# One memory layer and six transformer layers on one core: a shorter pipeline at the hand-over, and cleared buffers awaited before the stream starts

### What is the reference?

```python
def _forward(hidden, ...):                 # the memory layer, its end
    ...
    retrieved = jnp.concatenate(outs, axis=1)
    out = retrieved @ Wo.T
    out = out * jax.lax.rsqrt(jnp.mean(out * out, -1, keepdims=True) + EPS) * norm_g
    gate = hidden @ gW.T + gb
    return out * gate

def _L0_ffn_ref(x, ...):                   # 6 layers, 16 heads of 64, windows of 32
    for i in range(DEPTH):
        x = attn_layer(shift_tokens(x), Wqkv[i], q_scale[i], k_scale[i], Wo[i]) + x
        x = ffn_layer(shift_tokens(x), ln_g[i], ln_b[i], W1[i], b1[i], W2[i], b2[i]) + x
    return x

x = L0_attn_hidden
x = x + _layernorm(_L0_attn_ref(_layernorm(x, axis=-1), ...), axis=-1)
x = x + _layernorm(_L0_ffn_ref(_layernorm(x, axis=-1), ...), axis=-1)
return x
```

### Which lines change?

Three things change. First, in the output stage's loop VectorE scales `mid`(i-1) at the end of iteration i, right after centring it, where it scaled `mid`(i-2) in the middle; the placing copies move from group i-4 to i-3, the transposes from i-3 to i-2, and the loops get one iteration shorter. Second, all 72 bias matmuls run in iteration 1 and signal once. Third, in the stream TensorE, ScalarE and GpSimd wait for all six cleared buffers before their first tile, and the two large ones are cleared first. No arithmetic changes.

```diff
@@ -591,7 +591,7 @@
                     free(l, ("variance_logged", n - 4), ("attn_in_sbuf", n - 3), ("k_in_sbuf", n - 2), ("values_in_sbuf", n - 1))
                     project(n, par, 2, R2, "values_made")
 
-            pe.wait_ge(s["buffers_cleared"], 4)
+            pe.wait_ge(s["buffers_cleared"], 6)
             drive(pe, body)
 
         @block.scalar
@@ -642,8 +642,6 @@
                     act.activation(halves(queries_t[:, :, :]), banks(R0[:, :]), ACT.Copy).then_inc(s["q_in_sbuf"], 1)
                 if here(n, l):
                     rnorm(n, l, k_clamped, "k_sums_clamped", k_log, "k_logged", k_rnorm, "k_normed", "k_rnorm_ready")
-                if l is None and n == 1:
-                    act.wait_ge(s["buffers_cleared"], 6)
                 if here(n - 1, l):
                     wait(act, "k_transposed", n - 1, l)
                     wait(act, "scores_made", n - 2, l)
@@ -667,17 +665,17 @@
                     act.activation(centred_squares[:, :], b7[:, 0:P], ACT.Square).then_inc(s["mid_squared"], 1)
 
             act.preload_act_table_set(LN_EXP)
-            act.wait_ge(s["buffers_cleared"], 4)
+            act.wait_ge(s["buffers_cleared"], 6)
             drive(act, body)
 
         @block.vector
         def _(dve):
+            dve.memset(keys_t[:, :, :, :], 0.0).then_inc(s["buffers_cleared"], 1)
+            dve.memset(values_ring[:, :, :], 0.0).then_inc(s["buffers_cleared"], 1)
             dve.memset(q_sums[:, :, 1:2], 1e-24).then_inc(s["buffers_cleared"], 1)
             dve.memset(k_sums[:, :, 1:2], 1e-24).then_inc(s["buffers_cleared"], 1)
             dve.memset(eps[:, :], 1e-5).then_inc(s["buffers_cleared"], 1)
             dve.memset(norm_shift[:, :], 0.5 * SHIFT * float(np.log(2.0))).then_inc(s["buffers_cleared"], 1)
-            dve.memset(keys_t[:, :, :, :], 0.0).then_inc(s["buffers_cleared"], 1)
-            dve.memset(values_ring[:, :, :], 0.0).then_inc(s["buffers_cleared"], 1)
             dve.wait_ge(s["buffers_cleared"], 6)
             dve.sem_inc(s["keys_cleared"], 16)
             dve.sem_inc(s["w1_in"], 16)
@@ -799,7 +797,7 @@
                     wait(pool, "q_sin", n, l)
                     pool.tensor_tensor(Q4(normed_q[:, :]), Q4(normed_q[:, :]), table(par, 0), ALU.mult).then_inc(s["q_cos"], 1)
 
-            pool.wait_ge(s["buffers_cleared"], 4)
+            pool.wait_ge(s["buffers_cleared"], 6)
             pool.sem_inc(s["x_ready"], NW)
             drive(pool, body)
 
@@ -1581,7 +1579,7 @@
             pe.wait_ge(o_in, 16 * 7)
             pe.wait_ge(s["weights_ready"], 3)
             pe.wait_ge(s["ones_ready"], 1)
-            for i in range(GROUPS + 3):
+            for i in range(GROUPS + 2):
                 g = i
                 if g < GROUPS:
                     if g >= 2:
@@ -1602,16 +1600,15 @@
                             mm = pe.matmul(OUT[g % 2][d, j * DIM:(j + 1) * DIM], RT[d, w * WIN:(w + 1) * WIN], woT[d, :],
                                            start=True, stop=True)
                     mm.then_inc(s["out_made"], 1)
-                l = g - 1
-                if 0 <= l < LAYERS:
-                    if l == 0:
-                        pe.wait_ge(T["w1_all_in"], 16)
-                        pe.wait_ge(T["s_in"], 16 * 6)
-                    for c in range(NC1):
-                        mm = pe.matmul(BIAS[:, l * NC1 + c:l * NC1 + c + 1], w1[:, l, c * P:(c + 1) * P], lnb[:, l:l + 1],
-                                       start=True, stop=True)
+                if g == 1:
+                    pe.wait_ge(T["w1_all_in"], 16)
+                    pe.wait_ge(T["s_in"], 16 * 6)
+                    for l in range(LAYERS):
+                        for c in range(NC1):
+                            mm = pe.matmul(BIAS[:, l * NC1 + c:l * NC1 + c + 1], w1[:, l, c * P:(c + 1) * P], lnb[:, l:l + 1],
+                                           start=True, stop=True)
                     mm.then_inc(s["biases_made"], 1)
-                g = i - 3
+                g = i - 2
                 if g >= 0:
                     if g >= 2:
                         pe.wait_ge(s["upper_placed"], g - 1)
@@ -1652,7 +1649,7 @@
             act.preload_act_table_set(LN_EXP)
             act.wait_ge(s["eps_ready"], 2)
             begin(0)
-            for i in range(GROUPS + 4):
+            for i in range(GROUPS + 3):
                 if i < GROUPS:
                     act.wait_ge(s["gated_centred"], i + 1)
                     squared(gated[i % 2], gated_unused, gated_var, i, "gated_squared")
@@ -1663,7 +1660,7 @@
                     act.wait_ge(s["mid_centred"], i)
                     squared(mid[(i - 1) % 2], mid_unused, mid_var, i - 1, "mid_squared")
                     rstd(mid_var, mid_log, mid_scale, i - 1, "mid_squared", "mid_logged", "mid_rstd", mid_eps)
-                g = i - 4
+                g = i - 3
                 if 0 <= g < GROUPS:
                     act.wait_ge(s["transposed"], g + 1)
                     dst = XS[64:128, :, g * G * WIN + 1:(g + 1) * G * WIN + 1].rearrange("p b (w i) -> p w b i", w=G)
@@ -1686,7 +1683,7 @@
                         pool.tensor_scalar(qv[:, :, c, 0:HALF], qv[:, :, c, 0:HALF], -1.0, None, ALU.mult)
                 if 2 <= g:
                     l = g - 2
-                    pool.wait_ge(s["biases_made"], l + 1)
+                    pool.wait_ge(s["biases_made"], 1)
                     pool.tensor_scalar(w1[:, l, :], w1[:, l, :], lng[:, l:l + 1], None, ALU.mult).then_inc(s["w1_scaled"], 1)
             pool.wait_ge(s["w1_scaled"], 1)
             pool.tensor_copy(T["w1_now"][:, :], w1[:, 0, :])
@@ -1730,14 +1727,7 @@
                     dve.tensor_reduce(out_squares[:, g, :], w3(squares[r]), AX.X, ALU.add).then_inc(s["out_summed"], 1)
                 if g == 0:
                     masks()
-                g = i - 2
-                if 0 <= g < GROUPS:
-                    if g >= 2:
-                        dve.wait_ge(s["transposed"], g - 1)
-                    dve.wait_ge(s["mid_rstd"], g + 1)
-                    dve.scalar_tensor_tensor(out=w3(mid_normed[g % 2]), in0=w3(mid[g % 2]), scalar=-1.0, in1=bc(mid_scale, g),
-                                             op0=ALU.mult, op1=ALU.mult).then_inc(s["mid_made"], 1)
-                g = i - 4
+                g = i - 3
                 if 0 <= g < GROUPS:
                     dve.wait_ge(s["transposed"], g + 1)
                     dst = XS[0:64, :, g * G * WIN:(g + 1) * G * WIN].rearrange("p b (w i) -> p w b i", w=G)
@@ -1759,7 +1749,14 @@
                     dve.wait_ge(s["x_summed"], g + 1)
                     dve.scalar_tensor_tensor(out=w3(mid[g % 2]), in0=bc(mid_sum, g), scalar=1.0 / DIM, in1=w3(xg(g)),
                                              op0=ALU.mult, op1=ALU.subtract).then_inc(s["mid_centred"], 1)
-            dve.wait_ge(s["biases_made"], LAYERS)
+                g = i - 1
+                if 0 <= g < GROUPS:
+                    if g >= 2:
+                        dve.wait_ge(s["transposed"], g - 1)
+                    dve.wait_ge(s["mid_rstd"], g + 1)
+                    dve.scalar_tensor_tensor(out=w3(mid_normed[g % 2]), in0=w3(mid[g % 2]), scalar=-1.0, in1=bc(mid_scale, g),
+                                             op0=ALU.mult, op1=ALU.mult).then_inc(s["mid_made"], 1)
+            dve.wait_ge(s["biases_made"], 1)
             dve.tensor_tensor(b1c[:, :, :].rearrange("p l c -> p (l c)"), BIAS[:, 0:LAYERS * NC1],
                               b1r[:, :, :].rearrange("p l c -> p (l c)"), ALU.add)
             dve.wait_ge(s["x_stored"], 16 * GROUPS)
```

### What does the profiler show before the change?

The page is one execution under the profiler, slowest core; times in us unless marked ns, Lnnn a source line. Parts: engine busy times, 40 slices in busy tenths (PEclk is TensorE's granted clock), DMA queues, the critical chain, the costliest instruction groups (busy, mean ns, idle before and its releaser), DMA issues. The chain is left out here.

```text
span 3393.6 us, 177569 instructions
## 1 busy us (share of the span) xinstructions
PE 3221.1 (95%) x74916; PEld 2424.9 (71%) x74916; DVE 2528.3 (75%) x4235; ACT 2656.3 (78%) x4307; POOL 2975.6 (88%) x1748
## 2 busy tenths in 40 slices
PE   4685899999999999999999999999999999999996
PEld 2463577777777777777777777777777777777776
DVE  6566577777777777777777777777777777777774
ACT  4455578888888888888888888888888888888885
POOL 1337789999999999999999999999999999999993
PEclk9557899999999999999999999999999999999998
DMA  0300111111211111211111211112111112111112
GB/s 28 120 7 27 48 34 33 33 35 39 70 31 36 32 34 44 63 37 31 37 31 50 59 32 36 31 37 65 42 33 32 36 31 55 35 36 32 33 35 64
DMA packets 96154, 137.83 MB, mean 41 GB/s; under 512 B 31840, under 2 KB 41312, under 8 KB 94816
## 3 DMA queue, kind: packets, MB, share of 16 engines
q1 hardware_dynamic: 95520, 136.98, 15.7%
q10 hardware_dynamic: 576, 0.05, 0.0%
HBM read 28.66 MB, written 4.19 MB: 10 GB/s over the span
## 5 line engine op out<-in xcount | busy, mean ns | idle before, releaser
L455 PE MATMUL R<-wqkv,xt 128*128 (+1 forms) x2304 | 1061.9, 597 | 8.9 <-POOL xt L776 8.9
L455 PEld LDWEIGHTS R<-wqkv,xt 128*128 128x128 f32 x2304 | 410.9, 191 | 384.6 <-issue 380.1
L798 POOL TENSOR_TENSOR rotated_q<-normed_q,scaled_tables 128x1024 f32<-128x1024 f32 x192 | 453.7, 2363 | 145.5 <-PE R L467 137.7
L800 POOL TENSOR_TENSOR normed_q<-normed_q,scaled_tables 128x1024 f32<-128x1024 f32 x192 | 455.0, 2370 | 15.1
L784 POOL TENSOR_TENSOR normed_k<-normed_k,scaled_tables 128x1024 f32<-128x1024 f32 x192 | 455.5, 2372 | 0.0
L793 POOL TENSOR_TENSOR rotated_k<-rotated_k,normed_k 128x1024 f32<-128x1024 f32 x192 | 454.2, 2366 | 0.1
L782 POOL TENSOR_TENSOR rotated_q<-rotated_q,normed_q 128x1024 f32<-128x1024 f32 x192 | 452.8, 2358 | 0.0
L780 POOL TENSOR_TENSOR rotated_k<-normed_k,scaled_tables 128x1024 f32<-128x1024 f32 x192 | 452.7, 2358 | 0.0
L484 PEld LDWEIGHTS b<-attn_out_t,wo 128*128 128x128 f32 x3072 | 374.6, 192 | 93.2 <-issue 93.2
L638 ACT ACTIVATE probs_t<-R 128x1024 f32<-128x1024 f32 x192 | 196.5, 1024 | 265.0 <-PE R L467 265.0
L484 PE MATMUL b<-attn_out_t,wo 128*128 128x128 f32 x3072 | 375.9, 276 | 2.1 <-issue 2.1
(11 more groups left out here) (267 smaller groups left out, 6768.1 us busy)
## 6 DMA issues: line engine op xcount, KB each, us to landing
values_ring<-values_raw SPq DMA_DIRECT2D x1536, 64.0 KB
wqkv<-in_Wqkv SPq DMA_DIRECT2D x6, 1536.0 KB, 6.9
MS<-in_hidden SPq DMA_DIRECT2D x2, 2048.0 KB, 8.6
wo<-in_Wo SPq DMA_DIRECT2D x6, 512.0 KB, 4.0
keys_t<-in_zeros SPq DMA_DIRECT2D x5, 512.0 KB, 4.1
w<-in_W SPq DMA_DIRECT2D x1, 2304.0 KB, 13.5
tab<-in_rotary SPq DMA_DIRECT2D x1, 2048.0 KB, 16.1
x_mid<-MS SPq DMA_DIRECT2D x8, 256.0 KB, 2.0
```

The costliest lines, as they stand in the source:

```text
L455: mm = pe.matmul(region[:, 512 * h:512 * h + 512], x_tile[:, par, :], wf[:, bass.ds(o, 512)], start=True, stop=True)
L798: pool.tensor_tensor(Q4(rotated_q[:, :]), swapped(normed_q[:, :]), table(par, 1), ALU.mult).then_inc(s["q_sin"], 1)
L800: pool.tensor_tensor(Q4(normed_q[:, :]), Q4(normed_q[:, :]), table(par, 0), ALU.mult).then_inc(s["q_cos"], 1)
```

### How long did it take before?

| | before |
|---|---|
| median of 3 runs | 3395.66 us (3391.87 to 3401.84) |
| the profiled execution: its own time | 3395.66 us |
| its span in the profile | 3393.6 us |
| granted TensorE clock, mean of the span | 0.961 |
| PE busy | 3221.1 us (95%) |
| POOL busy | 2975.6 us (88%) |
| ACT busy | 2656.3 us (78%) |
| DVE busy | 2528.3 us (75%) |
| output stage, in the timeline | about 228 to 296 us |
| first instruction of the stream on DVE | 297.13 us |

### Faster or slower?

Run time went up by 0.7%.

| | before | after |
|---|---|---|
| median of 4 runs | 3395.5 us (3391.87 to 3401.84) | 3420.19 us (3414.33 to 3426.2) |
| ratio, 95% interval | | 1.007 (1.0051 to 1.009): slower by 24.7 us |
| span of the profiled execution | 3393.6 us | 3415.9 us (+22.3) |
| granted TensorE clock, mean | 0.961 | 0.959 |

Beginning of the page of the changed kernel; busy times differ from those of before by 8.5 us on PE, 6.1 us on its weight loads and under 0.6 us on the other three engines. The work is the same; apart from matmuls that took longer on TensorE, the loss is waiting.

The account below looks back on a forecast made before the run. Before and at the start of the tile stream no engine was taken to be full, so latency sets the time. The terms 12 - 1.4 + 2.5 + 4 gave +17, so 3412 us, with 3402 to 3420 holding it 8 times in 10.

Parts of the forecast that it names:

- Step 1: Output stage: VectorE stops about 2 us in each of six iterations for the mid it has just centred, +12 us.
- Step 2: End of the output stage: the shorter tail, with fewer placing copies behind the last transpose, gives back about 1.4 us.
- Step 3: Output stage, iteration 1: 72 bias matmuls take six times 1.50 us and delay group 2's gate, about +2.5 us once.
- Step 4: Start of the stream: GpSimd and TensorE wait until the last large clearing ends at 301.57 us, +4 us.
- Step 5: Tile stream: its steady state should stay as before, and so should the clock; no time added.
- The other side: Output stage: wait falls into idle time, shorter tail saves a 7 us iteration, about 3391 us; within 0.3% had chance 0.2.

### Why was the prediction right in direction and near in size?

The forecast was slower, 3412 us with 3402 to 3420 us as its range; measured were 3420.19 us, at the upper bound (0.19 us above it), and +24.7 us where +16 to 17 was expected. Below, gated(g) is the start of VectorE's gated product for group g; `mid` is the input of the next layer norm, centred and then scaled.

**Main cause.** VectorE's scaling of `mid` was moved to the end of the iteration in which `mid` is centred. There it waits for ScalarE to square it and to take Ln and Exp. In the kernel before those 2 us passed while VectorE worked on the next group. With this one instruction moved, and nothing else, the kernel took 3409.04 us against 3396.95 us, ratio 1.0033 (1.0021 to 1.0044), and the distance from one group to the next became 8.54 us in the late iterations. With the whole old loop order put back into the changed kernel, and the other two changes kept, it took 3411.39 us, 8.8 us less than the changed kernel. By the traces the order is the largest of the three causes, with 8.7 us against the 7.63 us of the block of bias matmuls and the 4.27 us of the wait for six cleared buffers; these two together outweigh it. One iteration of the changed kernel on VectorE, from gated(5) to gated(6):

```profile
280.85 0.68 DVE L1721 TENSOR_TENSOR big<-pair,big 128x512 f32<-128x512 f32 x1
...
284.39 0.16 DVE L1741 SCALAR_TENSOR_TENSOR o_gated_v<-o_out_squares,o_gated_var 128x4 f32<-128x4 f32 x1 [0.23 <-ACT big L1630]
284.48 0.68 DVE L1746 TENSOR_REDUCE o_mid_sum<-MS 128x4 f32<-128x512 f32 x1
285.26 1.54 DVE L1750 SCALAR_TENSOR_TENSOR big<-o_mid_sum,MS 128x512 f32<-128x512 f32 x1
288.77 0.69 DVE L1757 SCALAR_TENSOR_TENSOR big<-big,o_mid_scale 128x512 f32<-128x512 f32 x1 [1.98 <-ACT o_mid_scale L1637]
289.38 0.68 DVE L1721 TENSOR_TENSOR big<-bank,big 128x512 f32<-128x512 f32 x1
```

The 8.53 us are 1.98 us of standing still and 6.55 us of the rest, nearly all of it work, with a wait of 0.23 us in it. Before, the shortest of the late iterations took 6.49 us.

**Step 1, the wait of about 2 us in six iterations, +12 us: the wait is as forecast, its cost somewhat smaller.** The first of them added 2.36 us where the scaling alone was moved, and the five from gated(2) to gated(7) added 9.27 us in the changed kernel, together 11.6 us. That is not 1.98 us each time: in the kernel before, one of the five took 8.47 us because ScalarE waited for TensorE (1.65 us for the gate, 0.44 us for the output product), and the new wait fell partly into that time. The five iterations also scatter in the old loop order, with the moment at which TensorE's clock rises: they took 33.48 us in the kernel before, 35.43 us with only the bias block, 36.32 us with only the clearing wait and 35.38 us in the changed kernel with its old loops back. By these the order costs 6.4 to 9.3 us there and 7.7 to 10.6 us in all, with the 2.36 us and the tail. The pair that differs in nothing else, the changed kernel and the one with the old loops back, gives 2.24 us up to gated(2), 7.37 us up to gated(7) and 0.90 us given back in the tail, 8.7 us in all; the times differ by 8.8 us.

**Step 2, the shorter tail gives back 1.4 us: near.** The forecast had no row for this term. The tail gave back 1.06 us (16.29 to 15.23 us from gated(7) to the end of the last placing copy).

**Step 3, the bias matmuls, +2.5 us once: this is the step that failed; that the block holds up group 2 was right, that the clock stays was wrong, and the size at gated(2) was off by 5 us.** The forecast took six times 1.50 us for the block and let the clock stay. With only the 72 bias matmuls put together in iteration 1 the block took 12.47 us in place of 9.0 us, and the projections of group 2 behind it took from 246.95 to about 252.2 us; in the kernel before, the same three groups of matmuls took 1.10, 1.05 and 1.08 us, here 2.06, 1.91 and 1.54 us. That makes 3.5 us for the block and 2.2 us for the projections on top of what the forecast counted. gated(2) came 7.63 us later. The kernel's total does not confirm that size: it grew by 2.5 us, with 6.5 us as the upper end of its interval. The granted clock was 1.00 from 234 to 237 us and 0.50 (1.2 GHz, the lower level) from 240 to 247 us, where the kernel before had 0.99. In the changed kernel both effects stand together: 2.36 + 7.63 = 9.99 us by the single edits, 9.87 us measured from gated(0) to gated(2).

**Step 4, waiting for six cleared buffers, +4 us: right.** With only this changed, the time from the last placing copy to the first tile's copy grew by 4.27 us, as in the changed kernel, and the stream behind it did not catch up. The two large clearings start 2.14 us apart (314.73 and 316.87 in the changed kernel), and twice 2.14 us is 4.28 us. Each has 1.76 us as its duration and about 0.38 us ahead of it, wherever it stands: 0.40 and 0.38 us in the kernel before, 0.37 us for the second one in the changed kernel. The first one there starts 1.38 us after VectorE fell idle, where a small clearing started 0.95 us after; those 0.43 us look like the same lead, which no run here tests by itself. The forecast took the end of the last large clearing in the kernel before, 301.57 us, and came out at 4.1 us by it.

**Step 5, the steady state of the stream stays: right.** From the ninth to the last tile 2857.0 us became 2857.2 us. The clock, of which the forecast said the same, did not stay in the output stage (step 3).

**The other side**, a time no worse than before because the wait falls into idle time and a whole iteration is saved, did not come. The wait did fall into idle time in part: VectorE's wait for ScalarE ahead of the gated products behind the first shrank by 2.7 us while that for the scale of mid grew by 19.9 us. The saved iteration was one of short copies, worth 1.06 us.

The terms corrected by the traces, 2.36 + 7.63 + 9.27 - 1.06 + 4.27 = 22.5 us, meet the 22.3 us between the spans. Three of the five are stretches of the same two traces, so this says mainly that nothing else lies between them; the 0.90 us less ahead of gated(0) and the 0.85 us more behind the first tile's copy cancel. The remaining 2.4 us to the medians' 24.7 us are within what the first eight tiles of the stream scatter by (142.7 to 148.4 us in eight traces), which stays unexplained.

**What stays open:** why clearing alone cost 7.5 us (3 to 10) in the total with 4.27 us at the hand-over, and the bias block alone 2.5 us (0 to 6.5) with 7.63 us at gated(2), a size that its interval leaves out. There is one trace of the kernel before, and its five iterations from gated(2) to gated(7) are the shortest of the four with the old order, so that differences to it can be 2 to 3 us too large. The sum of both changes in one kernel, the changed kernel with its old loop order back, was ratio 1.0046 (1.0030 to 1.0061), which is 10 to 21 us, and does agree with the 11.9 us of the two traces. The three changes alone cost 8.5, 2.5 and 7.5 us, together 18.5 us against the 24.7 us measured with all of them; the intervals of these times are wide enough to hold that gap.

### What carries over to other kernels?

In a stage without a full engine, follow one iteration around the engines: an operation that consumes another engine's result belongs behind work that does not need it, one group later, and moving it up puts the whole latency of the producer into every iteration (here 1.98 us of 8.53), and all of it is lost that does not fall into another wait. Offsets of one pipeline stage on several engines hang together: with TensorE's transposes one group earlier and the scaling that feeds them left where it was, the period was 10.24 us, worse than with both early (8.54 us) or both late (6.7 to 7.3 us on average). Small work that nobody waits for is better spread over the iterations than put in one block ahead of what the next engine needs: here the block held the next group up by 7.63 us.

### What was not expected of the hardware?

TensorE's clock fell inside a stretch in which the profile shows it busy without a gap. Ahead of the block it ran projections at a granted clock of 1.00; then came 72 pairs of a weight load of 128 columns and a matmul of a single column; the clock was 1.00 from 234 to 237 us, 0.64 from 237 to 240 us and 0.50 from 240 to 247 us. It rose again only during the last matmuls of the next group: 0.50 from 249 to 250.7 us, 0.73 from 250.7 to 252.2 us and 0.99 from there to 255 us. The same matmuls in twelves, with projections of 1.1 us each between them, ran at 0.99 to 1.00. It fell in the changed kernel and in the one with only the block moved, alike. The Trainium skill, page "TensorE: Matmul & The Clock Gate", Part 1, section "What's actually happening", puts it that "the default state is throttled, and activity releases the throttle", with the two levels 1.2 and 2.4 GHz. The trace agrees on the two levels (0.50 and 1.00); in this stretch, though, the clock fell while the profile shows TensorE busy without a gap.

VectorE's centring of `mid`, the same operation on 128x512 numbers, took 1.54 us once and 0.69 us another time (at 259.51). The first began at 285.26, 0.05 us after a product of two SBUF tiles had begun on GpSimd (285.21 for 1.04 us). The second began 0.01 us ahead of the same kind of product, which then took 1.57 us in place of 1.04 us. The kernel before shows the same pair of durations, so it is no part of the loss, but the longer one stands in the ring of 8.53 us. The Trainium skill, page "SBUF — State Buffer", section "Who interferes with whom", says that a VectorE instruction with two inputs in SBUF contends with a GpSimd instruction that reads SBUF; the centring reads its sums and `MS` from there, and the trace agrees, with 0.85 us more for VectorE or 0.53 us more for GpSimd.
